# A two-layer attention kernel rebuilt: padded stacks, value sums by query half, one turning matmul for two blocks, and two first jobs of 128 queries

## The chip, the cores and the metric

The kernel runs on the 8 cores of one Trainium2 chip, each core on one image of the batch, with no traffic between cores. The metric is the device time of the slowest core in microseconds (us), as a median of several executions. An execution is also profiled: its span runs from the first to the last instruction of the slowest core.

The engines are named as in the profile: PE (TensorE matmuls), PEld (its weight loads), DVE (VectorE), ACT (ScalarE), POOL (GpSimd) and SP (the queue that issues transfers). Each runs its own list of instructions in order, and semaphores join the lists.

## The reference

Each core has 1024 tokens (32x32) of 32 channels. Two attention layers follow each other:

```python
# layer 0, h: group norm of x in 8 groups of 4 channels over all tokens, times gamma, plus beta
q = h @ wq + bq;  k = h @ wk + bk;  v = h @ wv + bv
x = h + (softmax(q @ k.T * C ** -0.5) @ v) @ wp + bp
# layer 1: queries and keys have 4 channels, values 32
q = x @ Wf + bf;  k = x @ Wg + bg;  v = x @ Wh + bh
x = gamma * (softmax(q @ k.T) @ v) + x
```

So each layer has a 1024x1024 score matrix, a maximum for each query, an exponential, and a product with the values. Layer 1 can only begin on tokens whose layer 0 is done, and each of its queries needs the keys of all tokens.

## The kernel before, in words

Scores are wanted to nearly full precision from matmuls on rounded (fp32r) operands. So `x_st` holds each token's 32 channels three times (rounded, the remainder, rounded) and some rows of ones, and `g_st` holds queries multiplied by `q k^T` weights in the matching pieces; one matmul over up to 128 rows gives scores. Both are 128x1024.

Queries are worked in four blocks of 256 (`BLOCK`). Names in `PE_ORDER` are steps, `@0` and `@1` the layer:

- N, W, G, V: statistics of the group norm, weight products, `g_st` of a block, values of half the tokens.
- S (line 375): scores with queries on partitions, two matmuls of 256 columns. DVE takes a maximum over 512 columns (line 507), and when a block has four of them a maximum of those (line 512).
- M (line 385): the maxima of a block are turned into a row, which ACT writes into `g_st` (line 295).
- X (line 393): the scores again, with keys on partitions and the maximum already subtracted, two matmuls of 256 columns. ACT takes the exponential of 128x512 into `probs` (line 304).
- O (line 411): values times `probs`. Each of four matmuls has 64 columns of weights, so two halves of the array (outputs in partitions 0 to 63 and 64 to 127) take a query half each. There is one O step for every X step, 32 in all.
- T (line 427): the sums, kept in `o_sb` by ACT (line 281), are turned so that queries lie on partitions; DVE divides (lines 517, 521). In layer 0, Y (line 433) turns them back three times over, DVE adds them to `x_full` (line 536), ACT rounds (line 269) and DVE takes the remainder (line 489). Then layer 1 does W, G, V again before its S steps.
- Z (line 333): matmuls on zeros, which fill time on PE.

The order of every engine is written out by hand: `PE_ORDER`, and `ACT_ORDER` and `DVE_ORDER` derived from the order of the two rings of three PSUM banks, `ring_a` (W, G, S, T, Y) and `ring_b` (V, M, X, K). SP only loads at the start and stores four blocks at the end.

Of the kernel before, what the change touches and what calls it, by code (L numbers as in the profile page):

```python
# [70 lines left out]

# [2 lines left out]

# [1 line left out]

# [1 line left out]

# [26 lines left out]
DVE_ORDER = with_others(RING_A, {  # L123
    "W0@0": "l0@0 l1@0 l2@0", "G0@0": "l3@0", "W0@1": "l0@1", "G0@1": "l1@1", "T3@0": "l2@1", "S2@1": "l3@1"})
X_HI = [s for s in ACT_ORDER if s[0] == "h"]
G_HI = [s for s in ACT_ORDER if s[0] == "g"]
O_KEPT = [s for s in ACT_ORDER if s[0] == "o"]
X_LOWERED = [s for s in DVE_ORDER if s[0] == "l"]
MAXIMA = [f"M{b}@{l}" for l in range(LAYERS) for b in range(BLOCKS)]

GN_PARTS, GN_ROW, GN_OFF, GN_SPREAD, GN_SCALE, GN_SHIFT = range(1, 7)


def attention_layers(nc, xq_in, x_in, a_in, b_in, out):
    with ExitStack() as ctx:
# [3 lines left out]
        def psum(name):  # L139
            return ctx.enter_context(nc.psum_tensor(name, [P, BANK], F32))  # L140
# [28 lines left out]
        x_st = [sb(f"x_st{i}", [P, N], F32R) for i in range(LAYERS)]
        g_st = [sb(f"g_st{i}", [ROWS, N], F32R) for i in range(LAYERS)]  # L170
# [448 lines left out]
```

## Time and profile before

| | |
|---|---|
| runs | 74.66, 75.05, 75.63 us; median 75.05 us |
| span of the profiled execution, slowest core | 73.5 us (cores 70.8 to 73.5) |
| busy in that span | PE 62.1, PEld 47.7, DVE 38.6, ACT 31.9, POOL 5.3 us |
| mean granted TensorE clock | 0.954 on the slowest core, 0.951 to 0.975 over the cores |

The record holds no time of the profiled execution besides its span; the median is 1.55 us longer than the span, which is what lies around it. "Granted" clock is the share of full speed that the chip let TensorE have. The page's chain of waits is the work that ended last, followed backwards; the stage table gives busy time of each engine in a stretch of the span.

### The profile page before, as it was taken

To read this page: it belongs to the slowest core of one execution; us is meant where nothing else is said; L and a number is where in the kernel's file an instruction comes from. 1 tells how busy PE (TensorE), PEld (TensorE's weight loads), DVE (VectorE), ACT (ScalarE), POOL (GpSimd) and SP (SyncE) were. 2 spreads that over 40 slices of the span, in tenths; PEclk is the share of its full clock that TensorE was granted. 3 is DMA by queue.
4 is the path that set the end of the run, shared out by engine and by line. 5 is a ranking of instruction groups with operands and counts; after the bars stand their busy time and mean duration, and the time that the engine had idled before them with its cause. 6 is when DMAs were issued, how large, how long until landed. Compare 5 with 4: busy or idle time off the path is not lost.

```text
span 73.5 us, 1767 instructions; the slowest of 8 cores (70.8 to 73.5 us)
## 1 busy us (share of the span) xinstructions
PE 62.1 (84%) x478; PEld 47.7 (65%) x478; DVE 38.6 (52%) x92; ACT 31.9 (43%) x72; POOL 5.3 (7%) x12
## 2 busy tenths in 40 slices
PE   0036998979999999999999968899999999999910
PEld 0025776945967776876777636779878777677700
DVE  1033478778563465853447499763625658520330
ACT  0600583005555363197495223260843834758310
POOL 5601690000000000000000000000000000000000
PEclk9999999999999999999999999755599999999999
DMA  0972000000000000000000000000000000110011
GB/s 0 184 154 84 0 0 0 0 0 4 0 9 0 0 0 0 0 13 0 0 0 0 9 0 0 0 0 0 0 0 0 9 0 0 18 22 9 0 18 18
DMA packets 1540, 1.01 MB, mean 14 GB/s; under 512 B 1147, under 2 KB 1403, under 8 KB 1532
## 3 DMA queue, kind: packets, MB, share of 16 engines
q10 hardware_dynamic: 256, 0.53, 3.2%
q1 hardware_dynamic: 1276, 0.38, 2.8%
q8 instruction: 5, 0.08, 0.5%
q14 instruction: 3, 0.02, 0.1%
HBM read 0.78 MB, written 0.13 MB: 12 GB/s over the span
## 4 chain that ended last, share of the span: by engine, by line
PE 78%; DVE 7%; issue 5%; DMA 4%; ACT 1%; DVEq 1%; ACTq 0%
PE o_ps L411 25%; PE ring_a L375 18%; PE ring_b L393 12%; PE o_ps L333 5%; PE ring_b L365 4%; DMA x_quarters<-x_quarters_in 4%; PE ring_b L385 3%; PE ring_a L357 3%; DVE mx_part L507 2%; PE ring_a L427 2%; PE ring_a L433 2%; PE ring_a L348 2%; PE o_ps L339 2%; PE ring_a L350 1%; DVE bn_parts L453 1%
## 5 line engine op out<-in xcount | busy, mean ns | idle before, releaser
L507 DVE TENSOR_REDUCE mx_part<-ring_a 128x2 f32<-128x512 f32 x32 | 21.9, 690 | 12.5 <-PE ring_a L375 12.0
L304 ACT ACTIVATE probs<-ring_b 128x512 f32<-128x512 f32 x32 | 18.0, 597 | 10.5 <-PE ring_b L393 10.5
L411 PE MATMUL o_ps<-probs,val 128*64 128x128 f32 x256 | 20.8, 291 | 0.0
L375 PE MATMUL ring_a<-x_st,g_st 128*128 128x256 f32 x64 | 17.9, 379 | 0.9 <-DVE g_st L502 0.3
L411 PEld LDWEIGHTS o_ps<-probs,val 128*64 128x64 f32 x256 | 14.1, 141 | 4.0 <-issue 1.3
L375 PEld LDWEIGHTS ring_a<-x_st,g_st 128*128 128x128 f32 x64 | 12.3, 244 | 4.7 <-issue 4.5
L393 PE MATMUL ring_b<-g_st,x_st 128*128 128x256 f32 x64 | 12.8, 318 | 0.0
L393 PEld LDWEIGHTS ring_b<-g_st,x_st 128*128 128x128 f32 x64 | 10.6, 221 | 0.7 <-issue 0.6
L273 ACT CAST g_st<-ring_a 128x256 fp32r<-128x256 f32 x8 | 3.0, 372 | 6.2 <-PE ring_a L357 6.2
L295 ACT ACTIVATE g_st<-ring_b 1x256 fp32r<-1x256 f32 x8 | 3.0, 372 | 5.1 <-PE ring_b L385 5.0
L339 PE MATMUL o_ps<-bn_row,pack_a 128*128 128x1 f32 x2 | 0.6, 348 | 4.9 <-DVE bn_row L455 4.9
L333 PE MATMUL o_ps<-zeros 128*128 128x256 bf16 x18 | 4.4, 404 | 0.0
L517 DVE RECIPROCAL rec<-ring_a 128x2 f32<-128x2 f32 x8 | 1.4, 169 | 5.8 <-PE ring_a L427 5.7
L281 ACT COPY o_sb<-o_ps 128x128 f32<-128x128 f32 x8 | 2.1, 266 | 5.0 <-PE o_ps L411 5.0
L489 DVE TENSOR_TENSOR x_st<-x_full,x_st 32x256 fp32r<-32x256 f32 x8 | 3.6, 459 | 1.0 <-ACT x_st L264 0.4
L357 PE MATMUL ring_a<-x_st,w_st 128*128 128x256 f32 x8 | 3.5, 440 | 0.7 <-DVE mx_part L507 0.4
L385 PE MATMUL ring_b<-pack_a,mx 128*1 128x128 f32 x16 | 3.7, 323 | 0.2 <-DVE mx L512 0.2
L502 DVE TENSOR_TENSOR g_st<-ring_a,g_st 32x256 fp32r<-32x256 f32 x8 | 3.4, 422 | 0.9 <-ACT g_st L273 0.6
L365 PEld LDWEIGHTS ring_b<-w_st,x_st 128*128 128x128 f32 x16 | 3.4, 292 | 0.5 <-issue 0.4
L339 PEld LDWEIGHTS o_ps<-bn_row,pack_a 128*128 128x128 f32 x2 | 0.5, 310 | 4.9 <-issue 4.9
L365 PE MATMUL ring_b<-w_st,x_st 128*128 128x64 f32 x16 | 3.6, 361 | 0.0
L357 PEld LDWEIGHTS ring_a<-x_st,w_st 128*128 128x128 f32 x8 | 2.1, 266 | 1.5 <-issue 1.5
(43 smaller groups left out, 37.7 us busy)
## 6 DMA issues: line engine op xcount, KB each, us to landing
x_rep<-x_rep_in ACTq DMA_DIRECT2D x1, 384.0 KB, 5.8
pack_a<-pack_a_in ACTq DMA_DIRECT2D x1, 129.5 KB, 3.0
x_quarters<-x_quarters_in SPq DMA_DIRECT2D x1, 128.0 KB, 2.9
out<-out_sb SPq DMA_DIRECT2D x4, 32.0 KB, 1.6
pack_b<-pack_b_in SPq DMA_DIRECT2D x1, 115.6 KB
```

The source lines that it names most:

```text
L273: nc.scalar.copy(g_st[l][:, block_cols(i)], bank_a("G" + s[1:])[0:ROWS, 0:BLOCK]).then_inc(g_hi, 1)
L304: nc.scalar.activation(probs[j % NP][:, :], bank_b(s)[:, :], ACT.Exp, scale=SCALE[l]).then_inc(b_free, 1)
L333: nc.tensor.matmul(o_ps[0][:, BLOCK:BANK], zeros[:, 0:P], zeros[:, :], start=True, stop=True)
L357: nc.tensor.matmul(bank[0:ROWS, 0:BLOCK], w_st[l][:, 0:ROWS], x_st[l][0:ROWS, block_cols(i)], start=True, stop=True).then_inc(a_full, 1)
L365: last = nc.tensor.matmul(bank[:, t * VW:(t + 1) * VW], x_st[l][0:ROWS, tile(i * KT // 2 + t)], w_st[l][:, ROWS:WCOLS], start=True, stop=True)
L375: last = nc.tensor.matmul(bank[:, t * BLOCK:(t + 1) * BLOCK], g_st[l][:, tile(b * BLOCK_TILES + t)], x_st[l][0:ROWS, block_cols(k)], start ...
L385: last = nc.tensor.transpose(bank[0:1, tile(t)], mx[l][:, q:q + 1], ident)
L393: last = nc.tensor.matmul(bank[:, k * BLOCK:(k + 1) * BLOCK], x_st[l][0:ROWS, tile(part_of_keys * SLOT_KEYS + k)], g_st[l][:, block_cols(b ...
L411: last = nc.tensor.matmul(o_ps[g % NO][q * VW:(q + 1) * VW, 0:BLOCK // 2], val[l][:, kt, :], probs[O_ORDER.index(s) % NP][:, q0:q0 + BLOCK ...
L489: nc.vector.tensor_tensor(lo, x_full[l][X_LO, block_cols(i)], lo.bitcast(F32), ALU.subtract).then_inc(x_lo, 1)
L502: nc.vector.tensor_tensor(lo, bank[G_LO, 0:BLOCK], lo.bitcast(F32), ALU.subtract).then_inc(a_free, 1)
L507: nc.vector.reduce_max(mx_part[l][:, tiles, k:k + 1], bank[:, :].rearrange("p (t k) -> p t k", k=BLOCK), AX).then_inc(a_free, 1)
```

## The change

The host code and the kernel body are written anew. What the parts do:

- **Start.** One load of x (128x256) feeds the statistics and, by eight R matmuls with a strip of identities, the stack `x_st`; the separate 384 KB load of x is gone. The norm is not applied to x: its scale and shift go into the weights (`t1`, then U and W), and into `g_scale`.
- **Jobs.** Work is cut into 11 jobs of (layer, query tiles of 128, key tiles). Layer 0 has two jobs of one tile, then three of two. Layer 1's first four query tiles are done against keys 0 to 511 (jobs 5, 6) and later against the rest (jobs 7, 8), with the two partial sums joined by `alpha`; jobs 9 and 10 take all keys.
- **S** has two matmuls of 512 columns into a pair of banks, and DVE takes one negated maximum over the 1024 columns. **O** covers two exponentials, 16 steps instead of 32.
- **Layer 0 to layer 1.** T is one matmul with `[Wg Wg Wf Wf Wh I]`, for two blocks at once (`turn_two`). From its 81 columns and from `from_x`, which V now makes in the same matmul, DVE makes keys and queries (`kq`), their rounded and remaining parts (`tok_st`), values and tokens (`val1`). K turns `tok_st`; ACT and DVE copy keys and queries into `ks` and `qs`. Y, and W and G of layer 1, are gone.
- **Padding.** `ks`, `qs` and `tok_st` are 128 wide, zeros where they hold nothing. `val0` and `val1` give 64 columns.
- **Banks.** Two pairs for S, two banks (`x_ps`) for G, X, M and K together, one for T, one for O. Four counters, one for each engine, take the place of the semaphores, and each step has one counter value.

```diff
+JOBS = (
+    (0, (0,), ALL), (0, (1,), ALL), (0, (2, 3), ALL), (0, (4, 5), ALL), (0, (6, 7), ALL),
+    (1, (0, 1), KEYS_A), (1, (2, 3), KEYS_A), (1, (0, 1), KEYS_B), (1, (2, 3), KEYS_B),
+    (1, (4, 5), ALL), (1, (6, 7), ALL))
...
+NP, NO = 8, 2
+SLOTS_PER_O = 2
+NPAIRS = 2
...
+NX = 2
 PE_ORDER = (
-    "N0@0 N1@0 W0@0 Z8@0 G0@0 V0@0 G1@0 S2@0 S1@0 V1@0 Z2@0 S0@0 S3@0 S4@0 G2@0 M0@0 S5@0 S6@0 "
...
+    "Z19 P N R0 R1 R3 R2 Z7 U Z1 W Z2 G0 G1 Z1 V0 V1 S0.0 G2 G3 S1.0 S2.0 M0 X0.0 X0.1 S2.1 M1 O0.0 X1.0 T0 X1.1 "
...
+    "X4.0 X4.1 T3 S5.0 X4.2 S6.0 X4.3 O4.0 M5 O4.1 K3 X5.0 T4 M6 X5.1 X6.0 K4 O5.0 X6.1 S7.0 T5 S8.0 O6.0 S9.0 M7 "
...
+    "Z bn ag msq sq nm ve t0 t1 G uh ul wl l0 l1 b0 s0.0 l2 l3 b1 s1.0 s2.0 s2.1 e0 f0 y0 h0 d0 s3.0 q0 s3.1 e1 "
...
+                    for h in range(2):
+                        t = tiles[h] if half_job(j) else tiles[k]
+                        first_key = keys[0] * P + (0 if half_job(j) else h * BANK)
+                        last = q.run(nc.tensor.matmul, s_pair(s)[:, h * BANK:(h + 1) * BANK], left[:, cols(t)],
+                                     right[:, first_key:first_key + BANK], start=True, stop=True)
...
+                    if layer == 0 and len(tiles) == 2:
+                        last = q.run(nc.tensor.matmul, t_ps[:, 0:2 * (TURN + 1)], kept, turn_two,
+                                     start=True, stop=True)
...
+                        q.run(nc.vector.tensor_reduce, to, what, AX, ALU.max, negate=True).then_inc(dve_done, 1)
...
+                    elif kind == "f":
...
+                        for n, t in enumerate(tiles):
+                            last = q.run(nc.vector.scalar_tensor_tensor, out=kq[:, t, :],
+                                         in0=t_ps[:, n * (TURN + 1):n * (TURN + 1) + KQ], scalar=rec[:, j, n:n + 1],
+                                         in1=from_x[:, t, 0:KQ], op0=ALU.mult, op1=ALU.add)
+                        last.then_inc(dve_done, 1)
```

Every instruction of the new kernel is issued by one helper (`q.run`, line 295), so its rows are told apart by their tiles. How the order moves is shown at three places; `xN` counts instructions that repeat.

PE in the dense part of layer 0, before (S is `ring_a<-x_st,g_st`, X is `ring_b<-g_st,x_st`, O is `o_ps<-probs,val`):

```order
L411 MATMUL o_ps<-probs,val 64x128 x4
L375 MATMUL ring_a<-x_st,g_st 128x256 x2
L393 MATMUL ring_b<-g_st,x_st 128x256 x2
L411 MATMUL o_ps<-probs,val 64x128 x4
L375 MATMUL ring_a<-x_st,g_st 128x256 x2
L393 MATMUL ring_b<-g_st,x_st 128x256 x4
```

And now (S is in `s_ps`, X in `x_ps<-g_st,x_st`, T in `t_ps`, M has `neg_max`, K has `tok_st`):

```order
L295 MATMUL s_ps<-x_st,g_st 128x512 x2
L295 MATMUL x_ps<-ident,neg_max 1x128 x2
L295 MATMUL s_ps<-x_st,g_st 128x512 x2
L295 MATMUL x_ps<-g_st,x_st 128x256 x4
L295 MATMUL o_ps<-probs,val 64x128 x8
L295 MATMUL x_ps<-g_st,x_st 128x256 x4
L295 MATMUL o_ps<-probs,val 64x128 x8
L295 MATMUL x_ps<-ident,tok_st 128x128
```

S matmuls are twice as wide, and an O step has eight matmuls where it had four. Over the whole program O stands in 27 separate rows before and in 15 now.

PE between the layers, before (`x_full` and `o_norm` belong to the tokens of layer 1, the last two rows are its first X and a further S):

```order
L375 MATMUL ring_a<-x_st,g_st 128x256 x2
L333 MATMUL o_ps<-zeros 128x256 x2
L357 MATMUL ring_a<-x_st,w_st 128x256
L420 MATMUL ring_b<-pack_a,x_full 128x32 x8
L375 MATMUL ring_a<-x_st,g_st 128x256 x2
L365 MATMUL ring_b<-w_st,x_st 128x64 x4
L375 MATMUL ring_a<-x_st,g_st 128x256 x2
L357 MATMUL ring_a<-x_st,w_st 128x256
L385 MATMUL ring_b<-pack_a,mx 1x128 x2
L333 MATMUL o_ps<-zeros 128x256 x6
L375 MATMUL ring_a<-x_st,g_st 128x256 x2
L393 MATMUL ring_b<-g_st,x_st 128x256 x2
```

And now (`ks,qs` are steps of layer 1, `g_st,x_st` and `pack_t` of layer 0):

```order
L295 MATMUL t_ps<-pack_t,o_sb 128x164
L295 MATMUL s_ps<-ks,qs 128x512 x2
L295 MATMUL x_ps<-g_st,x_st 128x256 x2
L295 MATMUL s_ps<-ks,qs 128x512 x2
L295 MATMUL x_ps<-g_st,x_st 128x256 x2
L295 MATMUL o_ps<-probs,val 64x128 x8
L295 MATMUL x_ps<-ident,neg_max 1x128 x2
L295 MATMUL o_ps<-probs,val 64x128 x8
L295 MATMUL x_ps<-ident,tok_st 128x128 x2
L295 MATMUL x_ps<-qs,ks 128x256 x2
L295 MATMUL t_ps<-pack_t,o_sb 128x164
L295 MATMUL x_ps<-ident,neg_max 1x128 x2
```

Layer 1's first S and X steps now stand between the last steps of layer 0, where before they came after a stretch of turning, weights and filling.

DVE at the same place, now (`t_ps` readers are the division and the token steps of a job, `tok_st` the rounded and remaining parts, `qs` the copy after K, `neg_max_b` the maximum of job 7):

```order
L295 TENSOR_REDUCE neg_max<-s_ps 128x2
L295 TENSOR_TENSOR tok_st<-kq,tok_st 128x2x2x4
L295 CAST qs<-x_ps 32x256
L295 RECIPROCAL rec<-t_ps 128x2
L295 SCALAR_TENSOR_TENSOR val<-t_ps,rec,from_x 128x2x32 x2
L295 SCALAR_TENSOR_TENSOR kq<-t_ps,rec,from_x 128x16 x2
L295 CAST tok_st<-kq 128x2x2x8
L295 TENSOR_TENSOR tok_st<-kq,tok_st 128x2x2x4
L295 CAST qs<-x_ps 32x256
L295 TENSOR_REDUCE neg_max_b<-s_ps 128x2
```

The token steps of a job stand ahead of the next maxima in the same queue.

## Rows read from the trace of the kernel before

**Rows 1.** The page: span, and busy time and share of each engine.

```profile
span 73.5 us, 1767 instructions; the slowest of 8 cores (70.8 to 73.5 us)
PE 62.1 (84%) x478; PEld 47.7 (65%) x478; DVE 38.6 (52%) x92; ACT 31.9 (43%) x72; POOL 5.3 (7%) x12
```

**Rows 2.** Stage table: stretch, us, PE PEld DVE ACT POOL busy, clock, DMA, GB/s.

```profile
20.40:34.00 13.60, 13.60 (x125) 10.14 (x124) 8.12 (x18) 7.13 (x16) 0.00 (x0) 1.00 0.01 3
...
42.00:46.50 4.50, 3.20 (x21) 1.97 (x20) 3.95 (x9) 1.78 (x6) 0.00 (x0) 1.00 0.02 4
46.50:51.00 4.50, 4.47 (x21) 3.74 (x21) 2.19 (x6) 1.21 (x4) 0.00 (x0) 0.53 0.00 0
51.00:54.40 3.40, 3.40 (x24) 2.80 (x22) 2.16 (x4) 1.79 (x4) 0.00 (x0) 0.61 0.00 0
```

**Rows 3.** Chain of waits, early and between layers: start us, us, what.

```profile
1.06 2.87 DMA x_quarters<-x_quarters_in
...
6.19 0.56 PE o_ps L339 x2
...
8.12 1.82 PE o_ps L333 x8
...
18.70 0.85 PE ring_b L393 x4
...
52.95 0.94 PE o_ps L411 x8
```

**Rows 4.** Chain of waits, dense part: start us, us, what.

```profile
25.01 0.43 PE ring_a L375 x2
25.44 0.23 PE ring_b L393 x2
25.67 0.59 PE o_ps L411 x8
...
28.77 0.26 PE ring_a L427
29.03 0.22 PE ring_b L385 x2
...
34.38 0.41 PE ring_a L348 x2
...
38.09 1.09 PE o_ps L411 x16
...
40.35 0.56 PE ring_b L365 x4
...
68.43 1.49 PE o_ps L411 x24
```

**Rows 5.** Order of time: engine line, idle before and its releaser in brackets.

```profile
18.50 1.06 PE L393 MATMUL ring_b<-g_st,x_st 128*128 128x256 f32 x4
...
24.94 0.30 PEld L375 LDWEIGHTS ring_a<-x_st,g_st 128*128 128x128 f32 x2 [0.17 <-issue]
...
70.05 0.27 ACT L281 COPY o_sb<-o_ps 128x128 f32<-128x128 f32 x1 [1.46 <-PE o_ps L411]
```

**Rows 6.** Groups by line: busy us, mean ns of one, idle before.

```profile
L507 DVE TENSOR_REDUCE mx_part<-ring_a 128x2 f32<-128x512 f32 x32 | 21.9, 690 | 12.5 <-PE ring_a L375 12.0 <-PE ring_a L357 0.4
L512 DVE TENSOR_REDUCE mx<-mx_part 128x2 f32<-128x8 f32 x8 | 1.3, 161 | 1.2 <-DVE mx_part L507 0.5
L529 DVE SCALAR_TENSOR_TENSOR out_sb<-ring_a,rec,x_tok 128x32 f32<-128x32 f32 x8 | 1.6, 247 | 0.7 <-DVE rec L517 0.7
L517 DVE RECIPROCAL rec<-ring_a 128x2 f32<-128x2 f32 x8 | 1.4, 169 | 5.8 <-PE ring_a L427 5.7
L273 ACT CAST g_st<-ring_a 128x256 fp32r<-128x256 f32 x8 | 3.0, 372 | 6.2 <-PE ring_a L357 6.2
L502 DVE TENSOR_TENSOR g_st<-ring_a,g_st 32x256 fp32r<-32x256 f32 x8 | 3.4, 422 | 0.9 <-ACT g_st L273 0.6
L551 POOL TENSOR_TENSOR rstd<-var_eps,half_pow 128x1 f32<-128x1 f32 x1 | 0.6, 555 | 3.9 <-DVE var_eps L467 3.9
```

More of the change, by code:

```diff
@@ L126 @@
-G_HI = [s for s in ACT_ORDER if s[0] == "g"]
-O_KEPT = [s for s in ACT_ORDER if s[0] == "o"]
[L128 to L134, printed above, removed]
+A_COLS, A_WIDTH = columns((("avg", P), ("strip", P), ("gamma", 1), ("beta", 1)))
+W_ROWS = C + 1
+W_COLS, W_WIDTH = columns((("lq", W_ROWS), ("rk", GCOLS), ("lv", W_ROWS), ("rp", C), ("pr", WCOLS), ("t1", ROWS),
+                           ("gd", STACK), ("beta", 2), ("gamma1", 1)))
@@ new lines @@
+T_COLS, T_WIDTH = columns((("two", 2 * (TURN + 1)), ("one", TURN + 1), ("gamma1", 1)))
+NP, NO = 8, 2
+SLOTS_PER_O = 2
+NPAIRS = 2
+NX = 2
+RING_KINDS = "GXMK"
+PE_ORDER = (
[5 rows of a table added]
+).split()
+ACT_ORDER = (
[3 rows of a table added]
+).split()
+DVE_ORDER = (
[3 rows of a table added]
+).split()
+POOL_ORDER = (
+    "ones one half strip lo pr rstd turn pad0 one1 pad1 tok k0 q0 ks "
+).split()
+STORED = tuple(int(s[1:]) for s in DVE_ORDER if s[0] == "w" and s[1:].isdigit())
+RING_S = [s for s in PE_ORDER if s[0] == "S"]
+RING_X = [s for s in PE_ORDER if s[0] in RING_KINDS]
@@ L135, in attention_layers, with where @@
+O_ORDER = [s for s in PE_ORDER if s[0] == "O"]
+O_KEPT = [s for s in ACT_ORDER if s[0] == "o"]
+COUNTED_PE = [s for s in PE_ORDER if s[0] != "Z"]
+def where(name):
+    a, _, b = name[1:].partition(".")
+    return int(a or 0), int(b or 0)
+def attention_layers(nc, x_in, a_in, i_in, w_in, t_in, out):
     with ExitStack() as ctx:
@@ new lines, in _ @@
+                        q.wait_ge(pe_done, pe_at("T" + O_KEPT[g - NO][1:]))
+                    q.run(nc.scalar.copy, o_sb[g % NO][:, :], o_bank(j)[:, 0:P]).then_inc(act_done, 1)
+                elif kind == "k":
+                    q.wait_ge(pool_done, pool_at("ks"))
+                    q.wait_ge(pe_done, pe_at(f"K{j}"))
+                    q.run(nc.scalar.copy, ks[0:ROWS1, job_cols(j)],
+                          x_bank(f"K{j}")[0:ROWS1, 0:P * len(JOBS[j][1])]).then_inc(act_done, 1)
+                elif kind == "a":
+                    i = FIRST_HALF[j]
+                    q.wait_ge(dve_done, dve_at(f"c{j}"))
+                    for n, t in enumerate(JOBS[j][1]):
+                        last = q.run(nc.scalar.activation, alpha[:, t:t + 1], neg_max[:, i, n:n + 1].bitcast(F32),
+                                     ACT.Exp, bias=neg_max[:, j, n:n + 1].bitcast(F32), scale=-1.0)
+                    last.then_inc(act_done, 1)
@@ new lines, in _ @@
+                    q.wait_ge(dve_done, dve_at("Z"))
+                    before = [int(where(o)[0]) for o in PE_ORDER[:PE_ORDER.index(s)] if o[0] == "O"]
+                    if before:
+                        q.wait_ge(act_done, act_at(f"o{before[-1]}"))
+                    for _ in range(int(s[1:])):
+                        q.run(nc.tensor.matmul, o_ps[0][:, BANK - 256:BANK], zeros[:, 0:P], zeros[:, :], start=True, stop=True)
+                    continue
+                j, k = where(s)
@@ L575, with put @@
     pack_a = np.zeros((P, A_WIDTH), f)
-    pack_b = np.zeros((B_ROWS, B_WIDTH), f)
-    def put(name, row, col, what):
+    pack_w = np.zeros((W_ROWS, W_WIDTH), f)
+    pack_t = np.zeros((P, T_WIDTH), f)
+    eye = np.eye(C, dtype=f)
+    def put(pack, places, name, row, col, what):
         what = np.asarray(what)
-        col += B_COLS[name].start
-        pack_b[row:row + what.shape[0], col:col + what.shape[1]] = what
+        what = what[None, :] if what.ndim == 1 else what
+        col += places[name].start
+        pack[row:row + what.shape[0], col:col + what.shape[1]] = what
@@ new lines @@
+    put(pack_w, W_COLS, "lq", 0, C, column(L0_conv_bq))
+    for part in range(STACK // C):
+        put(pack_w, W_COLS, "rk", 0, part * C, np.asarray(L0_conv_wk).T)
+        put(pack_w, W_COLS, "gd", 0, part * C, np.diag(np.asarray(L0_conv_gamma)))
+    put(pack_w, W_COLS, "rk", 0, CONSTROW, column(L0_conv_bk))
+    put(pack_w, W_COLS, "lv", 0, 0, np.asarray(L0_conv_wv).T)
+    put(pack_w, W_COLS, "lv", 0, C, column(L0_conv_bv))
+    put(pack_w, W_COLS, "lv", C, C, np.ones((1, 1), f))
+    put(pack_w, W_COLS, "rp", 0, 0, L0_conv_wp)
@@ new lines @@
+    put(pack_w, W_COLS, "gamma1", 0, 0, np.repeat(np.asarray(L1_conv_gamma).reshape(1, 1), W_ROWS, axis=0))
+    for half in range(2):
+        for name, col in (("two", half * (TURN + 1)), ("one", 0)):
+            put(pack_t, T_COLS, name, half * VALS, col, tokens)
+            put(pack_t, T_COLS, name, half * VALS + C, col + TOK, np.ones((1, 1), f))
+    put(pack_t, T_COLS, "gamma1", 0, 0, np.repeat(np.asarray(L1_conv_gamma).reshape(1, 1), P, axis=0))
+    group_mean = np.kron(np.eye(GROUPS, dtype=f), np.full((CPG, CPG), 1 / (QUARTERS * CPG), f))
```

929 lines of the change are left out of this document (560 added, 369 removed), and 18 rows, old and new, of tables (ACT_ORDER, DVE_ORDER, PE_ORDER).

## The prediction

> **What bounds the kernel now.** I read the busy table first. PE is busy 62.1 of 73.5 us, DVE 38.6, ACT 31.9 [rows 1]. That says where to look, not why, so the stage table comes next. From 20.4 to 34.0 us PE is busy for the whole 13.6 us [rows 2]: there the kernel is bound by PE's own work. From 42.0 to 46.5 us PE is busy 3.20 of 4.50 us while DVE is busy 3.95: DVE turns layer 0's sums into layer 1's operands. In the next two stretches PE looks full again, at a granted clock of 0.53 and 0.61 [rows 2], that is mostly at the lower of its two levels, 1.2 GHz.
>
> The chain of waits gives the price of one step at either level. In the dense part S costs 0.43, X 0.23 and O 0.59 us [rows 4]; X and S have the same shape, and the difference of 0.20 is paid after each O, where the next weight load stands idle 0.17 [rows 5]. One O alone is 0.59, two together 1.09, three 1.49 [rows 4], so one more costs 0.45 and each separate group 0.14 on top. Early, four X matmuls take 0.85 at 18.70 [rows 3] against 0.46 for four later. So PE was at the lower level until about 20.4 us, though the clock column reads 1.00 there; I trust durations. At the lower level an O takes 0.94 [rows 3]. The first X starts at 18.50 [rows 5], a quarter into the span.
>
> So three things can be shortened: the start, the slow passage from 42 to 54.4, and the price of 27 O groups. The rest is columns streamed through PE.
>
> **The change, part 1: the start.** x lands at 3.93 as before [rows 3] (same bytes, first in its queue), and two DVE steps end at 4.75. One more scalar_tensor_tensor at 0.25 [rows 6] with its hand-over ends at 5.05. In PE's queue 19 fillers and P now stand ahead of the statistics matmul N. Eight fillers took 1.82 [rows 3], so 19 take 4.3 us from about 1.5 to 5.8 if all run at the lower level. Uninterrupted work from 1.5 us should bring the upper level sooner than the broken work before; I take 5.4. P (0.41 for 128 columns, 0.34 for the rest by the same row) [rows 4] and N (at most 0.56) [rows 3] end at 6.6; the second statistics matmul ended at 6.75 [rows 3], so one matmul less pays for the fillers. Three small DVE steps (0.16 each) end at 7.1, the power on POOL (0.56) [rows 6] at 7.7, three more DVE steps at 8.3, U (0.45) at 8.8. R's eight matmuls and seven fillers lie inside these waits. Rounding the weights and taking their remainder (0.3 each) ends at 9.5, G0 at 9.9, ACT's copy (0.37) and DVE's remainder (0.42) [rows 6] with hand-overs at 10.9. V's eight matmuls at 0.14 [rows 4] fill PE until then, and S0.0 starts at **11.05**.
>
> **Part 2: PE's work after that**, at the upper level:
> - S: 16 steps of 1024 columns. No row has 512 columns in one matmul. Two of 256 take 0.23, so 0.46 [rows 4]; it could be down to 0.23 if the load of weights set that pace, and not above 0.86, the price of two S steps before. I take 0.46, since its columns are the same: 7.4 us.
> - X: 28 steps at 0.23 make 6.4. The four of the first two jobs have four matmuls of 128 columns each; nearest is V, four weight loads in 0.56 [rows 4], the other end is 0.23. I take 0.5, nearer V, since the loads are the same: 2.0 us.
> - O: 15 groups, 14 of two old steps and one of four. 14 x 1.05, between 1.09 and 0.59 + 0.45, plus 1.95 (1.49 + 0.45) [rows 4]: 16.7 us. Leaving each group: 15 x 0.20 = 3.0 us. Before there were 27 groups, so 12 x 0.34 = 4.1 us go.
> - M: nine of two and two of one, 0.22 a pair [rows 4]: 2.2. T: six at 0.26; five as ordinary matmuls, three of 164 columns at 0.47 and two of 81 at 0.3, between 0.26 and 0.41 x 164/128 [rows 4]: 3.6. K: 0.9. G2, G3: 0.25.
>
> The sum is 7.4 + 6.4 + 2.0 + 16.7 + 3.0 + 2.2 + 3.6 + 0.9 + 0.25 = **42.45 us**. Without one wait O10 would end at 53.5.
>
> **Part 3: PE's waits**, found by walking the written order. DVE's maximum is the main one. No row has 1024 columns: 512 take 690 ns and 8 take 161 [rows 6], so 1.05 ns a column, and 1024 take 1.23 us, between that and twice 690. Sixteen make 19.7 us, against 21.9 + 1.3 [rows 6].
> - First jobs: s0.0 runs 11.8 to 13.05, then two remainders, a copy of 320 columns, and s1.0 to 15.6. S2.0, X0.0 and S2.1 each wait for one of these: 2.0 us.
> - Jobs 1 to 3: M3 stands behind s3.1 (with S4.1 and all of X2's second half queued behind it, and ACT's exponentials behind those), K0 to K2 behind the token steps. PE has other steps queued for most of it: 1.0 us.
> - Jobs 3 to 5: M5 waits for s5.0 (0.5). Then K4: after T4 come a division (0.17), four token steps (0.25 each, 2 x 64 channels a little more) [rows 6], a rounding and a remainder, about 2.0 us with hand-overs, and PE has only M6 and two X ahead of K4, with O5.0 and S7.0 queued behind: 1.4. Together 1.9 us.
> - Jobs 7 to 9: S9.1, M8, S10.0 and M9 follow maxima of DVE: 1.3 us.
>
> That is **6.2 us**. ACT hides: its exponentials keep their count, and an O step of 1.05 us covers the 0.6 us of each. POOL's zero fills end long before the first K; if they did not, K0 would be late by as much. SP's stores wait for DVE's last steps of a job alone, and nothing waits for a store but the end.
>
> **Part 4: the end.** After the last O, the same ACT copy, T, division and store follow. Before, O ended at 69.92 (68.43 + 1.49) [rows 4] and the span at 73.5 [rows 1]: 3.55 us.
>
> Sum: 11.05 + 42.45 + 6.2 + 3.55 = 63.25 us of span, against 73.5: 10.2 us less. With the 1.55 us by which the median of the runs (75.05) exceeds that span: **64.8 us**. What goes: 4 us before the first X (18.50 against about 14.4), 4 us of O groups, the lower level between the layers; the waits of part 3 are what is given back.
>
> **The rivals.**
> *Fewer waits (61 us).* If DVE's token steps and maxima hand over faster than I walked, half of the 6.2 us goes: 61.7; all of it would give 58.6. For it: before, PE had no idle in 13.6 us with DVE at 8.12 [rows 2]. Against it: DVE now has more steps in layer 0, ahead of the maxima in one queue. 14%.
>
> *One loss of clock (67.5 us).* Before, PE left the upper level right behind a stretch with 3.20 us busy in 4.50 and took until about 53.6 to come back (0.61 of full over 3.4 us is 2.65 us at half; 0.53 over 4.5 is 4.2 us) [rows 2]. The wait at K4 leaves PE with as little, and a slow start is alike: were the clock late there, the fillers last to 5.8, the eight R and seven Z run at half speed on the way to U, and U is 3 us late. Half speed for those 6.9 us loses at most 3.4: with 2.7, as some of it falls into waits, it is 67.5, and up to 68.2. 24%.
>
> *The change does not do what it says (66.5 us).* The one-tile jobs bring an early X but no early flow: their two maxima, and those of job 2, are all full-length steps in one queue. If PE also waits there for T0 and K0, that adds a token chain (1.7 us). And padding to 128 rows can bring nothing, as the stacks of before fill 128 rows too. 8%.
>
> *Slower, by the clock (over 76.6 us).* One mechanism: PE stays below full clock through both layers, because DVE's waits break its work all the time. 42.45 us at a mean clock c take 42.45/c. To lose the 10.2 us and 1.5 more, c must be below 0.78; the rows show 0.53 and 0.61 where it was low [rows 2], and then all of it would be near 85 us. Against it: 13.6 us at 1.00 with PE full [rows 2], and the waits I find are 6.2 in 48 us. 4%.
>
> *All clocks held a little lower (about 75 us).* Fuller PE could make the chip grant less than full clock on all cores. At c of 0.81, 42.45 us become 52.4, and all that was won is given back: no change that can be told. Before, dense stretches had 1.00 [rows 2], which speaks against it. 2%.
>
> The Trainium skill, page "TensorE: Matmul & The Clock Gate", Part 1, states a peak-current limit of 13/16 of the clock once three cores of a die run dense matmuls. By that rule the sum would be the last rival's. The trace disagrees: eight cores ran dense matmuls at 1.00 for 13.6 us [rows 2].
>
> **How the numbers follow.** The forecast has 48%, and the predicted time is its 64.8 us. The likely cases lie from 61 to 68.2. For 8 in 10 I take 60.0 to 69.0: below it most of "all waits gone" is left out, above it the two clock cases and some of a doubled loss. About 2% is what can be told from no change, that is 73.5 to 76.6. Faster: 48 + 14 + 24 + 8, less 1 for a worse mix: 0.93. Same: the held die and that mix: 0.03. Slower: 0.04.
>
> **What would show it.** First X near 14.4 us; S0.0 near 11. Maxima of 1.23 us. O groups of 1.05. PE's durations at the upper level from some 6 us on (S of 0.46), with no stretch near 0.53 between the layers. DVE as what ended PE's waits before S2.1, M3, K4 and M9. The last O about 3.55 us before the end. The prediction is wrong if matmuls of 512 columns cost more than their columns, if fillers delay N past 8 us, or if the clock column falls behind K4.

## The result, and the profile after

The changed kernel takes 64.03 us (median of 5 runs, 61.80 to 67.07) where the kernel before took 75.05 beside it: a ratio of 0.826, 95% interval 0.818 to 0.834. The ratio counts only the two fast executions, those within 1.5% of the shortest (61.80 and 62.47 us); over all five it would be 0.853. The forecast was 64.8 us and a range of 60 to 69. The total came out for a reason that the prediction did not give, and the list of cores shows it first. The profiled execution is the longest of the five, with its slowest core at 65.5 us.

The list of cores of the changed kernel, span and mean granted clock of each:

```profile
core 0: 62.5 us, clock 0.996
core 1: 58.3 us, clock 1.000
core 2: 60.2 us, clock 0.967
core 3: 60.4 us, clock 0.968
core 4: 61.0 us, clock 0.942
core 5: 65.5 us, clock 0.870
core 6: 58.4 us, clock 1.000
core 7: 60.4 us, clock 0.968
```

All eight do the same work. Two end at 58.3 to 58.4 us with the clock at 1.00 throughout; that is what the sum of the prediction priced, at 63.25. The others are later by what the clock took. In a second set of executions the spans fell on the same few values (the changed kernel again, below). The time is the slowest core's, so both halves have to be read: what a core needs at the upper level, from core 1, and what the clock adds.

The page after, which answers to [rows 1]: span, busy times, then the groups of O and of the maxima. All instructions now stand on one line of a helper, so groups are told apart by their tiles.

```profile
span 65.5 us, 1218 instructions; the slowest of 8 cores (58.3 to 65.5 us)
...
PE 59.6 (91%) x464; PEld 44.3 (68%) x464; DVE 34.8 (53%) x91; ACT 32.7 (50%) x77; POOL 8.4 (13%) x19
...
L295 PE MATMUL o_ps<-probs,val 128*64 128x128 f32 x256 | 18.5, 291 | 0.0
L295 DVE TENSOR_REDUCE neg_max<-s_ps 128x1 fp32r<-128x1024 f32 (+1 forms) x14 | 16.8, 1218 | 3.0 <-PE s_ps L295 3.0
```

The stage table of core 1, with the columns of [rows 2]: from the first S to the last O.

```profile
10.34:14.95 4.61, 3.41 (x19) 2.25 (x17) 4.52 (x8) 2.02 (x6) 2.21 (x3) 1.00 0.00 0
14.95:35.43 20.48, 20.48 (x203) 15.99 (x203) 14.68 (x38) 13.11 (x30) 0.00 (x0) 1.00 0.01 2
35.43:44.40 8.97, 8.26 (x62) 5.79 (x63) 6.67 (x16) 5.74 (x16) 0.00 (x0) 1.00 0.01 2
44.40:55.14 10.74, 10.72 (x123) 8.36 (x123) 4.57 (x15) 7.04 (x15) 0.00 (x0) 1.00 0.05 11
```

The stretch between the layers that stood at 0.53 and 0.61 in [rows 2] is gone on this core: the clock is at the upper level, and PE is busy 8.26 of 8.97 us where layer 1 begins. PE is the bound from 14.95 to 35.43 us and again from 44.40 us. The Trainium skill, page "TensorE: Matmul & The Clock Gate", Part 1, has the whole die taken to 13/16 of the clock, within about 5 to 20 us, once a third core on it runs dense matmuls. The traces disagree: all eight cores run this program, core 1 stands at 1.00 for the dense 20.48 us and on to 55.14 us, and [rows 2] and the durations below say the same.

The chain of waits of core 1 (start us, us, what), answering to [rows 3, 4]:

```profile
6.46 0.58 POOL rstd L295
...
13.77 1.14 DVE neg_max L295
...
18.81 0.46 PE s_ps L295 x2
...
20.41 0.67 PE x_ps L295 x4
21.08 0.18 PE t_ps L295 x2
...
24.65 1.02 PE o_ps L295 x16
...
39.10 1.23 DVE neg_max_b L295
...
46.48 0.11 PE t_ps L295
...
53.19 1.96 PE o_ps L295 x32
```

S of 1024 columns is 0.46, a group of two old O steps 1.02, of four 1.96, four matmuls of X (two steps) behind an O 0.67 (0.47 and 0.20 for leaving the group): within 0.03 of the prices taken from [rows 4]. T is not: 0.11 to 0.42.

The order of time of core 1 (start, us, engine, line, operation, count; idle before and its releaser in brackets), answering to [rows 5]:

```profile
10.34 0.72 PE L295 MATMUL s_ps<-x_st,g_st 128*128 128x512 f32 x2
...
12.39 0.73 PE L295 MATMUL s_ps<-x_st,g_st 128*128 128x512 f32 x2 [0.61 <-DVE neg_max L295]
...
13.60 1.11 PE L295 MATMUL x_ps<-g_st,x_st 128*128 128x128 f32 x8 [0.34 <-ACT g_st L295]
...
36.73 0.41 PE L295 MATMUL x_ps<-ident,tok_st 128*128 128x128 f32 x2 [0.35 <-ACT probs L295]
```

S0.0 starts at 10.34, the first X at 13.60 (18.50 before), and K4 waits 0.35 us, at 36.73.

The same on core 0, which ends 4.2 us later:

```profile
1.52 4.24 PE L295 MATMUL o_ps<-zeros 128*128 128x256 bf16 x19 [1.52 <-DVE zeros L295]
...
13.72 1.17 PE L295 MATMUL s_ps<-x_st,g_st 128*128 128x512 f32 x2
```

Its 19 fillers take 4.24 us (3.52 on core 1) and its S0.0, at 13.72, 1.17: lower level, 1.2 GHz. By durations core 0 never left it before about 18 us, though its mean granted clock reads 0.996. Core 4 fell at 9.6 us and had the upper level back at 16.5; core 5 fell at 9.8 and stayed low to 26.8; cores 2, 3 and 7 fell at 15.2 to 15.6 and were back at 18.7 to 19.0. Stage rows of cores 2 and 5:

```profile
12.00:15.00 3.00, 2.04 (x12) 1.35 (x11) 2.94 (x5) 1.01 (x4) 1.01 (x2) 1.00 0.00 0
15.00:18.00 3.00, 2.76 (x17) 1.90 (x17) 2.66 (x3) 1.05 (x3) 0.00 (x0) 0.54 0.02 5
...
21.00:24.00 3.00, 3.00 (x17) 2.67 (x14) 0.80 (x5) 0.91 (x3) 0.00 (x0) 0.50 0.00 0
```

The first two are core 2's: PE busy 2.04 of 3.00 us, waiting for maxima, then 0.54 of full clock. Core 1 is busy 2.03 us in the same stretch and keeps its clock, so the wait alone does not decide. The third is core 5's, full but at the lower level.

### The profile page after: what moved, and what is told of

Read it like the earlier page. It is cut to its first block, busy times and chain, and to the rows that moved or that the text cites. A ratio compares the mean times of both kernels' runs of the same rounds, so it can differ in the third digit from the quotient of the medians.

```text
span 65.5 us, 1218 instructions; the slowest of 8 cores (58.3 to 65.5 us)
## 1 busy us (share of the span) xinstructions
PE 59.6 (91%) x464; PEld 44.3 (68%) x464; DVE 34.8 (53%) x91; ACT 32.7 (50%) x77; POOL 8.4 (13%) x19
## 4 chain that ended last, share of the span: by engine, by line
PE 84%; DVE 7%; ACT 2%; issue 1%; POOL 1%; DVEq 0%
PE o_ps L295 34%; PE x_ps L295 29%; PE s_ps L295 15%; PE t_ps L295 6%; DVE neg_max_b L295 4%; ACT probs L295 1%; POOL rstd L295 1%; DVE pack_w L295 1%; ACT qs L295 1%; DVE zeros L295 0%; ACT o_sb L295 0%; ACT g_st L295 0%; DVE out_sb L295 0%; DVE mean_sq L295 0%; DVE rec L295 0%
## 5 line engine op out<-in xcount | busy, mean ns | idle before, releaser
L295 ACT ACTIVATE probs<-x_ps 128x512 f32<-128x512 f32 x32 | 18.1, 596 | 6.3 <-PE x_ps L295 5.8
L295 DVE TENSOR_REDUCE neg_max<-s_ps 128x1 fp32r<-128x1024 f32 (+1 forms) x14 | 16.8, 1218 | 3.0 <-PE s_ps L295 3.0
L295 PE MATMUL x_ps<-g_st,x_st 128*128 128x256 f32 (+1 forms) x40 | 8.8, 351 | 0.3 <-ACT g_st L295 0.3
L295 PEld LDWEIGHTS x_ps<-g_st,x_st 128*128 128x128 f32 x40 | 7.3, 246 | 2.2 <-ACT g_st L295 1.1
L295 PE MATMUL s_ps<-x_st,g_st 128*128 128x512 f32 x16 | 8.4, 620 | 0.0
L295 PE MATMUL x_ps<-qs,ks 128*128 128x256 f32 x32 | 7.0, 318 | 0.2 <-ACT qs L295 0.2
L295 PEld LDWEIGHTS x_ps<-qs,ks 128*128 128x128 f32 x32 | 4.7, 188 | 2.3 <-ACT probs L295 1.0
L295 PE MATMUL s_ps<-ks,qs 128*128 128x512 f32 x16 | 5.4, 426 | 0.1
L295 PE MATMUL x_ps<-ident,neg_max 128*1 128x128 f32 x20 | 4.5, 300 | 0.1
L295 PEld LDWEIGHTS s_ps<-x_st,g_st 128*128 128x128 f32 x16 | 3.8, 295 | 0.9 <-DVE neg_max L295 0.8
```

The source lines that it names most:

```text
L295: made = operation(*operands, **options)
```

## The experiments

Two questions: is the shape of the sum right on a core at the upper level (start, O groups, maxima, overlap of the layers), and what makes the clock differ from core to core. Spans of the best core answer the first, all eight the second. The first four runs stand beside 75.14 us of the kernel before, the next four beside 74.94, the last four beside 75.08.

### The fillers left out

```diff
-                    q.wait_ge(dve_done, dve_at("Z"))
...
-                    for _ in range(int(s[1:])):
+                    for _ in range(0):
```

> The changed kernel without any filler. Theory (fillers bring the upper clock level at 4 to 6 us): without them PE has its first long unbroken work only in the dense part, so every core is at the lower level until 20 us or later, as in the kernel before; spans 63 to 67 us, time 65 to 69. Rival (fillers do not matter, or cost by delaying N): 59 to 61 us of span, time 61 to 62.5.

Measured: 66.53 us (66.26 to 66.81), ratio 0.888, interval 0.878 to 0.898; cores 59.9 to 65.1. Core 2, the best, in order of time:

```profile
11.36 1.18 PE L295 MATMUL s_ps<-x_st,g_st 128*128 128x512 f32 x2
...
16.41 0.73 PE L295 MATMUL s_ps<-x_st,g_st 128*128 128x512 f32 x2
```

All eight cores reach S0.0 at the lower level, at 11.4 to 11.7 us, and S falls from 1.18 to 0.73 later: on three cores by 16.4 to 16.8 us, sooner than the 20 us expected, on the slowest (65.1) not before 23. The fillers are worth 1.6 us on the best core (59.9 against 58.3; 59.5 in another execution) and 2.2 to 2.5 us of time (against 64.32 and 64.03), though they only multiply zeros.

### Nine more fillers in the early waits

```diff
-V0 V1 S0.0 G2 G3 S1.0 S2.0 M0 X0.0 X0.1 S2.1
+V0 V1 S0.0 G2 G3 S1.0 F5 S2.0 M0 F2 X0.0 X0.1 F2 S2.1
```

F is Z into another bank.

> The changed kernel with nine more fillers on zeros in PE's queue, five behind S1.0, two behind M0, two behind X0.1, where PE waits for the first maxima. Theory (the clock is lost because PE waits there): the cores that lost it at about 15 us in the profiled run (spans 60.2 to 60.4) come to 58.5 to 59, and the slowest core then is one that lost it before 10 us or began late, so the time falls by 0 to 1.5 us from 62.0. Rival (the loss has nothing to do with these waits): as many cores as before show a granted clock near 0.967 and the time stays within 0.5 us, or grows by up to 1 us where the fillers run at half speed.

Measured: 64.50 us (64.15 to 64.57), ratio 0.862, interval 0.853 to 0.870; cores 58.3 to 62.8. Stage rows of core 4, the best:

```profile
12.00:15.00 3.00, 2.83 (x20) 1.69 (x17) 2.94 (x6) 1.00 (x4) 0.67 (x1) 1.00 0.00 0
15.00:18.00 3.00, 3.00 (x30) 2.44 (x31) 2.44 (x4) 1.46 (x4) 0.00 (x0) 1.00 0.03 5
```

The wait is filled, 2.83 against 2.03 of 3.00 us on core 1 of the changed kernel, and no core fell at 15. The cores that fell there in the changed kernel have a mean clock of 0.966 to 0.968: 22 of 80 in its ten executions, none of 32 in the four of this run. But four cores stood at the lower level from the start to about 17 us and end at 62.6 to 62.8, two fell at 9.4 and 9.6 (61.4, 61.5), and one at 11.0 (59.8). One of the three losses was taken away and the time did not follow, since the other two set the slowest core.

### The maximum over half the columns

```diff
-to, what = neg_max[:, j, k:k + 1], pair[:, :]
+to, what = neg_max[:, j, k:k + 1], pair[:, 0:BANK]
```

Both kinds of maximum take 512 of 1024 columns, so the subtracted value is not the whole row's.

> The changed kernel with every maximum taken over half of its columns (the other half is left out; the softmax only needs some number near the maximum). 512 instead of 1024 columns: 0.69 instead of 1.22 us, 16 times, 8.5 us of DVE less. Theory (DVE's maxima end most of PE's waits, about 4.8 us on an undisturbed core): the undisturbed core comes from 58.3 to 55.5 to 56.5 us. Rival (PE's own work and the token steps set the pace, maxima are hidden): 57.7 to 58.3.

Measured: 62.80 us (62.11 to 63.71), ratio 0.830, interval 0.819 to 0.840. The best core ends at 57.4, seven of eight within 0.5 of it. The chain of waits of core 2:

```profile
13.79 1.09 ACT probs L295 x2
...
41.30 0.48 ACT alpha L295 x2
...
41.80 0.37 ACT qs L295
```

A maximum falls from 1218 to 683 ns, 16 of them by 8.6 us together, and the core gains 0.9. The wait of S9.1 for a maximum (39.10, above) is gone from the chain; exponentials at 13.79 and `alpha` and `qs` at 41.30 stand in its place. Maxima are mostly hidden, and what they uncover is ACT's. This tells against their 1.23 as the price of the waits. The loss at 15 us is gone here too: of 32 cores none has a mean clock between 0.95 and 0.99, and two whose 19 fillers took 3.94 and 4.01 us, as on cores that fell there, keep the upper level to the end of their work. So on cores that rise at that moment it is the wait for the maxima that costs the clock.

### Every O group cut in two

```diff
+if slot != slots[0] and j:
+    q.run(nc.tensor.matmul, o_bank(j)[:, 0:32], zeros[:, 0:P], zeros[:, 0:32], start=False, stop=False)
```

A full-width matmul on zeros between the two O of each later job makes 15 more groups.

> The changed kernel with one full-width matmul of zeros of 32 columns between the two halves of each O step but the first, so that O stands in 30 groups in place of 15. Theory (a group costs 0.14 to enter and 0.20 to leave): 15 times 0.34 plus some 0.05 for the matmul itself, 5 to 6.5 us more on an undisturbed core. Rival (the 0.20 after O is a wait for something else, and groups cost next to nothing): 0.5 to 1.5 us more.

Measured: 67.94 us (67.84 to 68.00), ratio 0.908, interval 0.901 to 0.915; best core 62.4 against 58.3. Order of time of that core:

```profile
25.26 0.66 PE L295 MATMUL o_ps<-probs,val 128*64 128x128 f32 x8
25.85 0.19 PE L295 MATMUL o_ps<-zeros 128*128 128x32 bf16 x1
25.97 0.66 PE L295 MATMUL o_ps<-probs,val 128*64 128x128 f32 x8
26.56 0.33 PE L295 MATMUL x_ps<-ident,tok_st 128*128 128x128 f32 x1
```

Two O with the split take 1.30 us from start to next start instead of 1.02: 0.28 a group, 0.12 of it the little matmul. The 4.1 us over 15 groups agree, 0.27. A separate group costs, as the prediction said, though less than its 0.34: 12 groups fewer are at most 3.2 us and not 4.1.

### The kernel before with its O steps in pairs

```diff
-X0@0 X1@0 S7@0 X2@0 G3@0 O0@0 S8@0 M1@0 X3@0 O2@0
+X0@0 X1@0 S7@0 X2@0 G3@0 S8@0 M1@0 X3@0 O0@0 O2@0
```

and so on, 15 groups in place of 27, with eight buffers of `probs` for four.

> The kernel before with its O steps moved together two by two (15 groups in place of 27) and eight buffers for probs in place of four, nothing else. Theory (each group costs what splitting one cost, 0.27 to 0.34): 12 groups fewer give 3.2 to 4.1 us, less what later O steps hold up: ratio 0.945 to 0.97. Rival (holding O back delays T and the passage between the layers by as much): ratio 0.98 to 1.01.

Measured: 73.41 us (73.18 to 73.98), ratio 0.983, interval 0.973 to 0.992. Stage rows of its core 2:

```profile
20.40:34.00 13.60, 13.32 (x137) 10.64 (x137) 7.90 (x19) 8.08 (x19) 0.00 (x0) 1.00 0.01 3
34.00:42.00 8.00, 7.16 (x72) 5.29 (x68) 5.41 (x15) 4.03 (x11) 0.00 (x0) 1.00 0.01 2
```

Only 1.3 us of the gain arrive (by the ratio), and not all of it need be the groups': between cores whose low spell between the layers is equally short, 3.4 us, the spans are 70.8 (core 7 of the kernel before) and 70.4 (core 2 here). PE now has holes (13.32 of 13.60 where [rows 2] has all of it). No O waits more than 0.20 us in this trace; the longest idle time of PE in layer 1's dense part is 0.76 us, before the M at 60.65, for an exponential, where core 7 of the kernel before waits 0.17 at 61.38. Where the rest of the 3.2 us went, and whether the change's own order, written for pairs, is part of what pairs are worth, is not shown.

### The kernel before with fillers

```diff
-"N0@0 N1@0 W0@0 Z8@0 ... S4@1 T3@0 S1@1 Y3@0 S2@1 Z2@0 G2@1
+"Z14@0 N0@0 N1@0 W0@0 Z8@0 ... S4@1 Z3@0 T3@0 S1@1 Z4@0 Y3@0 S2@1 Z5@0 G2@1
```

and 2 or 3 fillers at three early waits.

> The kernel before with fillers on zeros added: 14 ahead of N0, two to three at each wait of PE up to S5, three to five at the waits between the layers. Theory (the lower clock until 20.4 us and from 46.5 to 53.6 us is itself a large part of the 10 us): first X about 1.5 us earlier, no fall between the layers, 3 to 5 us less, ratio 0.93 to 0.96. Rival (PE mostly waits for DVE in these stretches, so a higher clock there gives little): ratio 0.98 to 1.01.

Measured: 72.44 us (72.31 to 72.86), ratio 0.971, interval 0.964 to 0.978. Stage rows of its core 4:

```profile
42.00:46.50 4.50, 4.22 (x32) 2.98 (x30) 4.01 (x8) 1.23 (x4) 0.00 (x0) 1.00 0.00 0
46.50:51.00 4.50, 4.50 (x36) 3.47 (x37) 3.47 (x7) 2.90 (x7) 0.00 (x0) 1.00 0.00 0
```

With PE kept busy (4.22 of 4.50 for 3.20) the clock stays at 1.00 through the stretches that had 0.53 and 0.61 [rows 2], on this core and on six others; in the kernel before all eight fall there, at 44.5 to 46.8 us. The run is worth 2.2 us of time by the ratio, 2.5 by the medians. Its first X still starts at 18.87, behind an S that waited 0.49 us for DVE's `g_st`, and its first O at 20.48 for 20.55: on this core nearly all of the gain is the passage between the layers.

### Layer 1's first steps behind K4

```diff
-X4.0 X4.1 T3 S5.0 X4.2 S6.0 X4.3 O4.0 M5 O4.1 K3 X5.0 T4 M6 X5.1 X6.0 K4 O5.0
+X4.0 X4.1 T3 X4.2 X4.3 O4.0 O4.1 K3 T4 K4 S5.0 S6.0 M5 X5.0 M6 X5.1 X6.0 O5.0
```

ACT's and DVE's orders follow.

> The changed kernel with layer 1's first steps (S5.0, S6.0, M5, M6, their maxima and X) moved behind the last K of layer 0, so that no step of layer 1 fills layer 0's end. Theory (work by key halves is what closes the passage between the layers): PE has nothing from O4.1 to the first M5, about 5 us less the moved 2.3 us that no longer fills other waits, so 3 to 5 us more on an undisturbed core, and a loss of clock besides. Rival (the passage was closed by the shorter chain of T, tokens, K alone): up to 1 us more.

Measured: 70.35 us (69.68 to 74.18), ratio 0.938, interval 0.926 to 0.951; best core 62.7, others to 67.8. Core 0, the best, between the layers:

```profile
35.00:40.00 5.00, 2.45 (x12) 1.35 (x12) 3.74 (x9) 1.06 (x3) 0.00 (x0) 1.00 0.00 0
```

PE is busy 2.45 of 5.00 us there, against 4.63 on core 1 of the changed kernel. Starting layer 1 inside the end of layer 0, which the jobs on half the keys allow, is worth 4.4 us on a core that keeps its clock, and more on others: core 3, at the lower level to about 18 us like core 0 of the changed kernel (62.5), fell again, to 0.70 of full from 45 to 50 us, and ends at 67.8.

### One first job of 256 queries

```diff
-(0, (0,), ALL), (0, (1,), ALL), (0, (2, 3), ALL),
+(0, (0, 1), ALL), (0, (2, 3), ALL),
```

with the orders rewritten for ten jobs.

> The changed kernel with one first job of two query tiles in place of two jobs of one, ten jobs in all, orders of all engines adjusted. It has one T, one division, one O entry fewer and no X of 128 columns (four of 0.4 become four of 0.23), but the first X waits for two maxima in place of one. Theory (the one-tile jobs pay by the early start): first X 1.2 to 1.5 us later, the undisturbed core 59.0 to 60.0 against 58.3. Rival (what they add in work eats it): 57.3 to 58.5.

Measured: 72.41 us (71.14 to 72.43), cores 65.6 to 70.9. S2.0 stood behind X1.1 in my order and DVE was busy only 0.69 of 5 us from 20 to 25 us on core 1, so by what was expected the order is at fault and the run says nothing on the jobs. With the scores and maxima of the next job moved forward:

> The two first jobs of 128 queries become one of 256, as in the run of the two-tile first job, but the scores and maxima of the third job now stand early, so that VectorE does not wait there. Theory (one-tile jobs start the flow early, 0.5 to 2 us): the first product X begins about 2.2 us later than 13.6 (two maxima of 1.22 more ahead of it, less one filler's wait), one O group and one T less are saved (0.3 plus 0.2), and the undisturbed core ends at 59 to 60.5. Rival (one-tile jobs bring nothing, since the passage later is bound by TensorE alone): undisturbed core at 58.3 or below, 57.8 at best. If VectorE again stands idle between 20 and 25 us the order is at fault and the run says nothing on the jobs.

Measured: 70.06 us (68.75 to 70.78), cores 64.3 to 68.5. Its core 0 in order of time:

```profile
12.39 0.73 PE L295 MATMUL s_ps<-x_st,g_st 128*128 128x512 f32 x2 [0.61 <-DVE neg_max L295]
14.56 0.58 PE L295 MATMUL x_ps<-ident,neg_max 128*1 128x128 f32 x2 [1.44 <-DVE neg_max L295]
15.59 1.22 PE L295 MATMUL x_ps<-g_st,x_st 128*128 128x256 f32 x4 [0.45 <-ACT g_st L295]
```

Up to its third S this core is core 1 of the changed kernel to a hundredth. Then M0 waits 1.44 us for a second maximum, the first X comes at 15.59 for 13.60, and it runs at the lower level (1.22 for four). No core of four executions ends before 64.3. So one-tile jobs bring the first X 2.0 us earlier and spare PE a wait in which the clock fell on this core (at 14.4 us). How much of the rest of the 6 us is theirs stays open: in the dense part too PE waited for exponentials (DVE busy 1.66 of 5.00 us from 25 to 30 on core 2), which I put down to my order, without a run that shows it.

### The changed kernel again, a shorter start, and fewer late fillers

```diff
-"Z19 P N R0 R1 R3 R2 Z7 U Z1 W Z2 G0 G1 Z1 V0 V1 S0.0
+"Z16 N P R0 R1 R3 R2 Z7 U Z1 W Z2 G0 G1 Z1 V0 V1 S0.0
...
+"Z16 N P R0 R1 R3 R2 U W G0 G1 V0 V1 S0.0
```

Unedited:

> The changed kernel itself, unedited, beside the next three. Theory (eight cores do the same work and differ by their clock alone): a core whose clock rises at 4 to 5 us and stays up ends at 58.2 to 58.5, one that falls at about 10 or 15 us or rises late at 60 to 65.5, and the time is the slowest core's span plus 1.55: 61.8 to 64.0 in most runs. Rival (the spread of the earlier profile was that chip's or that run's alone): all eight cores within 1 us, and 60 to 60.5.

Measured: 64.32 us (63.87 to 66.97), ratio 0.857, interval 0.852 to 0.862. Spans of three of its five executions:

```
60.5 60.9 62.5 58.4 58.4 60.2 62.4 60.3   64.20 us
60.1 58.6 62.2 58.4 62.5 62.4 62.4 62.2   64.32 us
60.3 60.2 60.4 59.3 60.1 62.3 60.5 59.3   63.87 us
```

The values are those of the first profile (58.3 to 58.6; 60.1 to 60.5; 60.9 to 61.0; 62.2 to 62.5), and some at 59.3, on other cores each time. Over the ten executions of the unedited kernel 18 of 80 cores end by 58.6, and the slowest of eight always lost 2 us or more, 4.1 in the median (62.4 against 58.3). The time is 1.5 to 2.3 above it.

What a core loses goes with the moment of its first rise. The 19 fillers take 4.24 us where all of them run at the lower level, and less the earlier the clock rises. The sixteen cores of the two profiles of the unedited kernel:

| 19 fillers, us | next seven, us | then | cores | spans, us |
|---|---|---|---|---|
| 3.52 to 3.62 | 0.94 | no fall | 4 | 58.3 to 58.4 |
| 3.93 to 4.14 | 0.94 | falls at 15.2 to 15.7 | 6 | 60.2 to 60.5 |
| 4.23 to 4.24 | 0.94 | falls at 9.3 to 9.8 | 3 | 60.9 to 65.5 |
| 4.23 to 4.24 | 1.67 | lower level to about 18 | 3 | 62.4 to 62.5 |

The values at 59.3 come from executions without a trace; the run with split O groups has two cores like them, which rise during the steps between the two sets of fillers, start S0.0 at 11.36 and 11.32 where its best core does at 10.48, never fall and end 0.9 above that core. The order has an exception: with the early waits filled, the core that fell at 11.0 had fillers of 3.54 us and then a wait of 0.36 us ahead of N. What sets the moment of the rise is open.

In the next two runs DVE also takes s1.0 ahead of `b1`, and POOL the reciprocal root ahead of `pr`. The second row of the diff:

> Three of the 19 first fillers go, TensorE does N ahead of P, VectorE the first s1.0 ahead of b1, and rstd stands ahead of pr on POOL. Theory (the start is a chain N, rstd, U, W, S0.0, and N waits on TensorE behind fillers and P): S0.0 begins 0.4 to 0.6 us earlier on an undisturbed core (9.8 in place of 10.3), which ends at 57.6 to 57.9; on a core whose fillers run at the lower level the three cost 0.67 together, so it gains 0.7 to 1.5; time 0.5 to 1.5 us shorter than the changed kernel's beside it. Rival (the number of early fillers decides when the clock rises): it rises later on more cores, the undisturbed core gains at most 0.2, and the time is the same or up to 2 us longer.

Measured: 65.94 us (63.05 to 68.90). Core 6, the best, ends at 57.8:

```profile
4.84 0.38 PE L295 MATMUL x_ps<-moments,pack_a 128*128 128x2 f32 x2
...
9.94 0.72 PE L295 MATMUL s_ps<-x_st,g_st 128*128 128x512 f32 x2
```

N starts at 4.84 for 5.48 and S0.0 at 9.94 for 10.34, so the chain of the start is read rightly and a core at the upper level gains 0.5. But four of eight cores reach S0.0 at the lower level (three in each profile of the unedited kernel), the slowest of a run ended at 60.8 to 67.3, and the time is not better (63.05 to 68.90, beside 63.87 to 66.97). The last row:

> As the run of the shortened start, and the eleven fillers between R2 and V0 (Z7, Z1, Z2, Z1) are gone too, the only work TensorE has between the reductions and the first products. Theory (those fillers keep the clock up through the waits of the start, where cores fell at about 10 us): more cores lose the clock before S0.0 and have it back only at 15 to 18 us, the slowest ends at 61 to 63 and the time is 0.5 to 2 us longer than the shortened start's. Rival (these fillers only delay U, W and V0): S0.0 another 0.1 to 0.3 us earlier, slowest core below the shortened start's, time 0.2 to 1 us shorter.

Measured: 66.42 us (63.85 to 66.70), best core 58.8. Core 1, one of those at 59.4:

```profile
8.97 0.77 PE L295 MATMUL x_ps<-x_st,w_st 128*128 128x256 f32 x2 [0.40 <-ACT w_st L295]
...
11.12 1.17 PE L295 MATMUL s_ps<-x_st,g_st 128*128 128x512 f32 x2
```

All eight cores run S0.0 at the lower level, and those that had the upper one fell before it. The fillers between R2 and V0 hold the clock through the start, as the theory said; the times, 66.42 and 65.94, do not tell the two runs apart. No version with all of the work beats the changed kernel in time; the one at 62.80 leaves out half of each maximum.

## Why the prediction was right in the total, and where its steps missed

**Total.** 64.8 forecast, 64.03 and 64.32 measured: luck, as two errors of opposite sign met. The undisturbed sum was 63.25 us of span; a core that keeps its clock takes 58.3, 5 us less. Losses of the clock on other cores put 4.1 us back in the median. The forecast's own case (no loss) would have been 59.9 us as a time, just below its range of 60 to 69. Its rival "one loss of clock" is what happens on most cores, at the start and not at K4; it was given 24% and priced at 2.7 us.

**Start: right, 0.7 too late.** S0.0 was put at 11.05, measured 10.34; first X 14.4 against 13.60. Fillers ended at 5.04 (5.8) and the reciprocal root began at 6.46 (7.1).

**PE's work: 42.45 forecast, 40.2 by the rows of core 1.** S 0.46 and M 0.22 as priced; 14 groups of two O at 1.02 and one of four at 1.96 make 16.2 (16.7); leaving them at 0.20 is 3.0 as priced; X of the first jobs 0.39 to 0.44 (0.5). The mis-sized term is T: five of layer 0 make 1.42 (0.23, 0.18, 0.42, 0.28, 0.31), six of layer 1 at 0.11 make 0.7, so 2.1 and not 3.6. I took one row of 0.26 [rows 4] six times. That T stands right behind an O, as do all four T of 0.26 in the chain of the kernel before; the one that stands behind an X takes 0.11:

```profile
37.94 0.11 PE ring_a L427
```

So the 0.26 held the price of leaving an O group, which the sum counts again among its 15 x 0.20.

**PE's waits: 6.2 forecast, about 4.6 left.** From S0.0 to the last O there are 44.8 us, and 40.2 are work. The first jobs lose 2.0 as forecast (4.61 us with 2.6 of work). Jobs 1 to 3 lose almost nothing (1.0 forecast). Jobs 3 to 9 lose 2.1 (1.9 + 1.3). K4's price of 1.4 missed: it idled 0.35, as DVE's division and token steps took from 35.09 to 36.48, 1.4 us and not 2.0. The releaser named is ACT's exponential, which ended at 36.59, 0.11 behind them; that the wait would go if either alone were shorter is not shown. Of the four waits that were to end with DVE, S2.1's does (0.24 us); K4's ends with ACT, and before M3 and M9 the trace lists none. The busy column shows only 1.93 of the 4.6 us as idle. The Trainium skill, page "Perfetto Trace Analysis", section "Tensor Engine Instruction (MATMUL, LD_WEIGHTS)", says that the profiler estimates the end of a matmul from the instruction's size and a delay, and does not observe it. The rows agree: a matmul of 0.27 by its row is followed 0.11 later by the next, so a gap up to 0.16 can hide in it.

**End: right.** 3.16 us behind the last O against 3.55.

**What went, as measured.** The start gives 4.9 us (18.50 to 13.60); without fillers the first X comes at 15.41 on the best core, so 3.1 of them are the rewritten start's and 1.8 the fillers'. O groups give at most 3.2 (0.27 each), forecast 4.1, and in the kernel before pairs brought only 1.3. The overlap of the layers gives 4.4 on a core that keeps its clock. Their sum, 12.5, is the difference of the best cores (70.8 and 58.3), but the pieces come from different kernels and the match is no proof. The clock between the layers, the third of the prediction's gains, was worth at most 2.2 us when given to the kernel before, with the early fillers in it. No run takes back the padding, the turning matmul for two blocks or the wider S alone; what these are worth is not shown.

**Rivals.** "Fewer waits": a quarter of them went, and with the smaller T and the earlier start a single core would give 59.9, but the time is not a single core's. "The change does not do what it says" fell: with the one-tile jobs the first X comes 2.0 us earlier, and the flow as well, since PE is full from 14.95 us and does not wait for T0 or K0. The two rivals of a lower clock for all cores fell: 1.00 in 20.48 dense us. The 85 us of the first of them does not follow from its own formula: 42.45 us at a clock of 0.61 or 0.53 make 69.6 or 80.1, and with the other terms 92 to 102.

## What to carry to other kernels

On eight cores the time is that of the worst clock history, so read every core: the best one gives the price of the work and the distance to the slowest what the clock costs, and an edit to the first is not seen in the time until the second is small. Take a step's price from several rows and look what stood before it, and price waits by the gap from start to start, not by the idle column. Before a start on the critical path is shortened, ask whether the work removed was what kept the clock up.

## What the runs showed of the hardware that was not expected

- The same program, on eight cores at once, gets the upper level by 5 us on some (19 fillers in 3.52 us) and near 18 on others, and loses it at two places of the program, 9.3 to 9.8 and 15.2 to 15.7 us. Which core does what changes from run to run, so spans fall on a few values 1 to 2 us apart. Which of the two places costs a core its clock goes with the moment of its first rise (3.52 to 3.62, 3.93 to 4.14 or 4.24 us of fillers); what sets that moment is open.
- The clock column reads 1.00 up to a core's first recorded change: core 0 stands at 0.996 with S at 1.17 in place of 0.72 until about 18 us. Durations decide.
- Putting a full-width matmul of 32 columns between two O costs 0.28 us, 0.12 for itself and 0.16 for leaving and entering the group.
- Matmuls on zeros raise the clock as others do: with them five of eight cores had the upper level at S0.0, without them none.
